# Attention scores on 32-row strips of the TensorE array instead of a block-diagonal Q

### Which function is being tuned?

```python
scale = HEAD_DIM ** (-0.5)
a = _layer_norm(audio_kv, ln_gamma, ln_beta)
Q = (hidden_states @ Wq.T).reshape(B, Tt, HEADS, HEAD_DIM).transpose(0, 2, 1, 3)
K = (a @ Wk.T).reshape(B, Ta, HEADS, HEAD_DIM).transpose(0, 2, 1, 3)
V = (a @ Wv.T).reshape(B, Ta, HEADS, HEAD_DIM).transpose(0, 2, 1, 3)
scores = jnp.einsum('bhtd,bhsd->bhts', Q, K) * scale
scores = jnp.where(mask, scores, jnp.float32(-jnp.inf))
attn = jax.nn.softmax(scores, axis=-1)
out = jnp.einsum('bhts,bhsd->bhtd', attn, V)
out = out.transpose(0, 2, 1, 3).reshape(B, Tt, D) @ Wo.T
return hidden_states + jnp.tanh(gate) * out
```

### What was edited?

The score product takes K and Q as they lie, each head on its own 32 rows of the array. Four heads go side by side and write four PSUM banks, one for each head; the three chunks lie in the columns of a bank. There are 36 matmuls of 100 columns for each group of heads in place of nine of 400. `ps_s` grows from three banks to four and `ps_w` shrinks from three to two; the waits follow. One semaphore step tells that a whole group is in PSUM, and a group begins when all of the last one is copied.

```diff
-        qblk_even = sb("qblk_even", [P, 2, G, HG, T], F32R)
+        q_h = sb("q_h", [P, 2, G, T], F32R)
+        q_l = sb("q_l", [P, 2, G, T], F32R)
...
-        ps_s = stack.enter_context(nc.psum_tensor("ps_s", [P, SC, 512], F32))
+        ps_s = stack.enter_context(nc.psum_tensor("ps_s", [P, HG, 512], F32))
...
-        ps_w = stack.enter_context(nc.psum_tensor("ps_w", [P, 3, 512], F32))
+        ps_w = stack.enter_context(nc.psum_tensor("ps_w", [P, 2, 512], F32))
...
+        def score_chunk(c):
+            return ps_s[:, :, c * T:(c + 1) * T]
...
+        NT_BANK, K_BANK, V_BANK, OUT_BANK = (0, 1, 0, 1), (0, 1, 0, 1), (0, 1, 1), 0
...
             def transposes(b, first, last_chunk):
                 pe.wait_ge(normed, b.n + 1)
                 for k in range(first, last_chunk + 1):
-                    u = U_NT + k
                     if not is_first(b):
-                        bank_free(b, u)
+                        if k == 0:
+
+                            pe.wait_ge(drained, UNITS * (b.n - 1) + 2 * DC + 1)
+                            if not (isinstance(b.n, int) and b.n < 3):
+                                pe.wait_ge(out_ready, b.n - 2)
+                        elif k == 1:
+                            pe.wait_ge(drained, UNITS * b.n)
+                        else:
+                            pe.wait_ge(drained, UNITS * b.n + k - 1)
...
             def scores(b, g):
                 if g == 0:
 
-                    pe.wait_ge(drained, UNITS * b.n + U_K + G)
+                    pe.wait_ge(drained, UNITS * b.n + 2 * DC)
                     pe.wait_ge(qblk_ready, b.n + 1)
+                if not (is_first(b) and g == 0):
+
+                    pe.wait_ge(s_kept, SC * (G * b.n + g))
+
                 for c in range(SC):
-                    if not (is_first(b) and g == 0):
-
-                        pe.wait_ge(s_kept, SC * (G * b.n + g - 1) + c + 1)
-                    at = slice(c * P, (c + 1) * P)
-                    split_product(ps_s[:, c, 0:GT], kTh[:, b.parity, g, at], kTl[:, b.parity, g, at],
-                                  qblk_h[b.parity][:, g], qblk_l[b.parity][:, g], True, True
-                                  ).then_inc(s_in_psum, 1)
+                    for q, k in ((q_h, kTh), (q_l, kTh), (q_h, kTl)):
+                        for j in range(HG):
+                            rows_j = slice(HEAD_DIM * j, HEAD_DIM * (j + 1))
+                            last = nc.tensor.matmul(ps_s[:, j, c * T:(c + 1) * T],
+                                                    k[rows_j, b.parity, g, c * P:(c + 1) * P],
+                                                    q[rows_j, b.parity, g],
+                                                    start=q is q_h and k is kTh, stop=k is kTl)
+                last.then_inc(s_in_psum, 1)
...
             def block_q_hi(b):
-                for j in range(HG):
-                    at = slice(HEAD_DIM * j, HEAD_DIM * (j + 1))
-                    nc.scalar.copy(qblk_h[b.parity][at, :, j], q_sb[at, :, bass.ds(b.n * T, T)]
-                                   ).then_inc(qblk_hi, 1)
+                nc.scalar.copy(q_h[:, b.parity], q_sb[:, :, bass.ds(b.n * T, T)]).then_inc(qblk_hi, 1)
...
+                act.wait_ge(s_in_psum, G * b.n + g + 1)
                 for c in range(SC):
-                    act.wait_ge(s_in_psum, SC * (G * b.n + g) + c + 1)
-                    nc.scalar.activation(probs[:, g, c], ps_s[:, c, 0:GT], ACT.Identity,
+                    nc.scalar.activation(probs[:, g, c].rearrange("p (j t) -> p j t", j=HG),
+                                         score_chunk(c), ACT.Identity,
                                          bias=mask_now[:, b.parity, c:c + 1]).then_inc(s_kept, 1)
...
-            nc.gpsimd.memset(qblk_even[:].bitcast(F32), 0.0).then_inc(qblk_zeroed, 1)
...
-            nc.gpsimd.memset(wqh[:].bitcast(F32), 0.0)
-            nc.gpsimd.memset(wql[:].bitcast(F32), 0.0).then_inc(qblk_zeroed, 1)
...
-            def block_q_lo(b, j):
-                at = slice(HEAD_DIM * j, HEAD_DIM * (j + 1))
-                dve.wait_ge(qblk_hi, HG * b.n + j + 1)
-                op = nc.vector.tensor_tensor(qblk_l[b.parity][at, :, j],
-                                             q_sb[at, :, bass.ds(b.n * T, T)],
-                                             qblk_h[b.parity][at, :, j], ALU.subtract)
-                if j == HG - 1:
-                    op.then_inc(qblk_ready, 1)
+            def block_q_lo(b):
+                dve.wait_ge(qblk_hi, b.n + 1)
+                nc.vector.tensor_tensor(q_l[:, b.parity], q_sb[:, :, bass.ds(b.n * T, T)], q_h[:, b.parity],
+                                        ALU.subtract).then_inc(qblk_ready, 1)
```

More of the change, by code:

```diff
@@ L75, in xattn_program @@
     VW = HEAD_DIM + 2
-    U_NT, U_K, U_OUT, U_V = 0, DC, 2 * DC, 2 * DC + 1
     UNITS = 2 * DC + SC
@@ L142, in xattn_program @@
         newton_b = sb("newton_b", [P, SC])
[L144 to L149, removed]
         probs_flat = probs[:].rearrange("p a c n -> p (a c n)")
@@ L162, in xattn_program @@
                   for i in range(2)]
-        ps_s = stack.enter_context(nc.psum_tensor("ps_s", [P, SC, 512], F32))
+        ps_s = stack.enter_context(nc.psum_tensor("ps_s", [P, HG, 512], F32))
         ps_av = stack.enter_context(nc.psum_tensor("ps_av", [P, 2, 512], F32))
-        ps_w = stack.enter_context(nc.psum_tensor("ps_w", [P, 3, 512], F32))
+        ps_w = stack.enter_context(nc.psum_tensor("ps_w", [P, 2, 512], F32))
         mask_bank = ps_av[:, 1]
-        q_banks = [[ps_s[:, 0], ps_s[:, 1], ps_s[:, 2], ps_w[:, 0]],
-                   [ps_w[:, 1], ps_w[:, 2], ps_av[:, 0], ps_av[:, 1]]]
+        q_banks = [[ps_s[:, 0], ps_s[:, 1], ps_s[:, 2], ps_s[:, 3]],
+                   [ps_w[:, 0], ps_w[:, 1], ps_av[:, 0], ps_av[:, 1]]]
+        def score_chunk(c):
+            return ps_s[:, :, c * T:(c + 1) * T]
+        NT_BANK, K_BANK, V_BANK, OUT_BANK = (0, 1, 0, 1), (0, 1, 0, 1), (0, 1, 1), 0
         def is_first(b):
@@ L176, in nT_bank @@
         def nT_bank(b, k):
-            return q_banks[0][k] if is_first(b) else ps_w[:, (U_NT + k) % 3]
+            return q_banks[0][k] if is_first(b) else ps_w[:, NT_BANK[k]]
         last_banks = [ps_av[:, 0], ps_av[:, 1], ps_s[:, 0], ps_s[:, 1]]
@@ L203, in out_bank @@
                 return ps_s[:, 2]
-            return ps_w[:, 0 if isinstance(b.n, int) and b.n == B - 2 else U_OUT % 3]
+            return ps_w[:, OUT_BANK]
         small_in = sem("small_in")
@@ L233, in xattn_program @@
         vb_ready = sem("vb_ready")
-        qblk_zeroed = sem("qblk_zeroed")
         pads_ready = sem("pads_ready")
@@ L386, in _ @@
                 nc.tensor.matmul(ps_s[:, 2, 0:P], ones[:], ones[:], start=True, stop=True)
-            def bank_free(b, u):
-                if not (isinstance(b.n, int) and UNITS * b.n + u - 2 <= 0):
-                    pe.wait_ge(drained, UNITS * b.n + u - 2)
             def transposes(b, first, last_chunk):
@@ L442, in k_projection @@
             def k_projection(b, g):
-                u = U_K + g
                 if is_first(b) and g < 2:
@@ L447, in k_projection @@
                 if g:
-                    pe.wait_ge(drained, UNITS * b.n + max(DC, u - 2))
+                    pe.wait_ge(drained, UNITS * b.n + DC + g - 1)
                 for k in range(DC):
                     if g == 0:
-                        pe.wait_ge(drained, UNITS * b.n + max(k + 1, u - 2))
-                    last = split_product(ps_w[:, u % 3, 0:S_EVEN],
+                        pe.wait_ge(drained, UNITS * b.n + max(k + 1, DC - 1))
+                    last = split_product(ps_w[:, K_BANK[g], 0:S_EVEN],
                                          wkh[:, k, g * P:(g + 1) * P], wkl[:, k, g * P:(g + 1) * P],
@@ L459, in v_projection @@
             def v_projection(b, c):
[L460 to L465, removed]
+                pe.wait_ge(drained, UNITS * b.n + 2 * DC + (-1, 0, 2)[c])
                 for k in range(DC):
                     at = slice(c * P, c * P + rows[c])
-                    last = split_product(ps_w[0:rows[c], u % 3, :], nTh[:, k, at], nTl[:, k, at],
+                    last = split_product(ps_w[0:rows[c], V_BANK[c], :], nTh[:, k, at], nTl[:, k, at],
                                          wvh[:, k], wvl[:, k], k == 0, k == DC - 1)
@@ L587, in step @@
                     if prev:
-                        pe.wait_ge(drained, UNITS * n.n + U_K + 2)
+                        pe.wait_ge(drained, UNITS * n.n + 2 * DC + 1)
                         out_projection(b.after(-1))
@@ L666, in keep_k_hi @@
                 act.wait_ge(k_in_psum, G * b.n + g + 1)
-                nc.scalar.activation(kTh[:, b.parity, g, 0:S], ps_w[:, (U_K + g) % 3, 0:S],
+                nc.scalar.activation(kTh[:, b.parity, g, 0:S], ps_w[:, K_BANK[g], 0:S],
                                      ACT.Identity, bias=k_bias[:, g:g + 1]).then_inc(k_hi, 1)
             def block_q_hi(b):
-                for j in range(HG):
```

(21 more changed lines are left out.)

### Where does the old version spend its time?

How to read it: one execution, slowest core, us unless ns; L and a number is a source line. 1 busy time by engine, 2 the same in 40 slices (tenths; PEclk the granted TensorE clock), 3 DMA queues, 4 the chain that set the end, 5 groups by cost and what they waited for, 6 DMA issues and landing times.

```text
span 574.3 us, 11952 instructions
## 1 busy us (share of the span) xinstructions
PE 561.0 (98%) x4255; PEld 490.2 (85%) x4255; DVE 478.6 (83%) x937; ACT 329.9 (57%) x561; POOL 112.7 (20%) x74
## 2 busy tenths in 40 slices
PE   8999998999999999999999999999999999999995
PEld 7999987879797988979797888979798888979784
DVE  4897696979889797979979797988979797987794
ACT  4664465655565665645565565645664575546562
POOL 2022221303131220303121220303121220313141
PEclk9999999999999999999999999999999999999997
DMA  8911100020020202011020202011020202000000
GB/s 269 354 33 52 53 1 2 15 80 18 17 84 1 81 14 81 15 45 51 14 81 0 81 14 80 15 34 62 8 88 0 81 14 80 15 25 21 6 29 28
DMA packets 16944, 29.33 MB, mean 51 GB/s; under 512 B 2924, under 2 KB 4972, under 8 KB 16920
## 3 DMA queue, kind: packets, MB, share of 16 engines
q1 hardware_dynamic: 16920, 29.01, 16.4%
HBM read 25.54 MB, written 3.46 MB: 50 GB/s over the span
## 4 chain that ended last, share of the span: by engine, by line
PE 57%; DVE 22%; issue 14%; ACT 4%; DMA 1%; POOL 1%; DVEq 1%; SPq 0%; POOLq 0%; ACTq 0%
PE ps_w L378 11%; PE ps_w L379 10%; PE ps_w L380 10%; DVE probs L956 6%; PE ps_s L378 5%; PE ps_s L380 5%; PE ps_s L379 5%; PE ps_av L500 5%; PE ps_w L400 3%; ACT probs L691 3%; DVE attnT L973 2%; DVE colmax L947 2%; DVE kTl L934 2%; DVE stats L795 2%; DVE colmax L951 2%
## 5 line engine op out<-in xcount | busy, mean ns | idle before, releaser
L778 POOL PARTITION_ALL_REDUCE rowmax<-colmax x64 | 102.2, 1596 | 411.5 <-DVE colmax L951 407.4
L686 ACT ACTIVATE probs<-ps_s,mask_now 128x400 f32<-128x400 f32 x192 | 107.1, 597 | 24.9 <-PE ps_s L380 23.7
L691 ACT ACTIVATE probs<-probs 128x1200 f32<-128x1200 f32 x64 | 77.1, 1205 | 71.2 <-DVE probs L956 71.2
L956 DVE TENSOR_TENSOR probs<-probs,rowmax 128x1200 f32<-128x1200 f32 x64 | 101.6, 1588 | 0.1
L378 PE MATMUL ps_w<-nTh,wkh 128*128 128x362 f32 x256 | 83.9, 328 | 0.3 <-issue 0.3
L379 PE MATMUL ps_w<-nTl,wkh 128*128 128x362 f32 x256 | 84.1, 329 | 0.0
L380 PE MATMUL ps_w<-nTh,wkl 128*128 128x362 f32 x256 | 83.6, 326 | 0.0
L378 PE MATMUL ps_w<-wvh,nTh 128*128 128x512 f32 (+1 forms) x192 | 78.3, 408 | 0.0
L500 PEld LDWEIGHTS ps_av<-probs,v_sb 128*33 128x33 f32 (+1 forms) x1344 | 56.6, 110 | 23.1 <-issue 13.5
L379 PE MATMUL ps_w<-wvl,nTh 128*128 128x512 f32 (+1 forms) x192 | 75.7, 394 | 0.0
L380 PE MATMUL ps_w<-wvh,nTl 128*128 128x512 f32 (+1 forms) x192 | 75.6, 394 | 0.0
(11 more groups left out here) (143 smaller groups left out, 1052.8 us busy)
## 6 DMA issues: line engine op xcount, KB each, us to landing
ctx_sb<-in_ctx SPq DMA_DIRECT2D x16, 512.0 KB, 4.1
ctx_sb<-in_ctx SPq DMA_DIRECT2D x16, 210.0 KB, 4.5
x_rows<-in_x SPq DMA_DIRECT2D x16, 200.0 KB
out_rows_dram<-x_rows SPq DMA_DIRECT2D x16, 200.0 KB
recip_bc<-recip_scratch SPq DMA_DIRECT2D x28, 100.0 KB, 2.1
v_sb<-in_xT SPq DMA_DIRECT2D x3, 800.0 KB, 7.8
probs<-in_wqT SPq DMA_DIRECT2D x4, 256.0 KB, 4.0
probs<-in_wvT SPq DMA_DIRECT2D x1, 1024.0 KB, 13.1
```

The source lines that it names most:

```text
L686: nc.scalar.activation(probs[:, g, c], ps_s[:, c, 0:GT], ACT.Identity, bias=mask_now[:, b.parity, c:c + 1]).then_inc(s_kept, 1)
L691: nc.scalar.activation(probs[:, g], probs[:, g], ACT.Exp, scale=scale).then_inc(probs_ready, 1)
L778: nc.gpsimd.partition_all_reduce(rowmax[:, g % 2], colmax[:, g % 2], P, bass.bass_isa.ReduceOp.max).then_inc(rowmax_ready, 1)
L956: nc.vector.tensor_tensor(probs[:, g], probs[:, g], rowmax[:, g % 2:g % 2 + 1].to_broadcast([P, SC, GT]), ALU.subtract).then_inc(shifted, 1)
```

### How long did it take before?

| | before |
|---|---|
| device time, median of 2 runs | 577.36 us (574.02 to 580.70) |
| profiled execution, its span | 574.3 us |
| TensorE matmul busy | 561.0 us, 98% |
| TensorE weight load busy | 490.2 us, 85% |
| VectorE busy | 478.6 us, 83% |
| ScalarE busy | 329.9 us, 57% |
| GpSimd busy | 112.7 us, 20% |
| granted clock, 70 to 525 us | 1.00 |

### What was predicted before the run?

The prediction took TensorE to bound the kernel: -2.8 us a batch for scores and +1.8 for waits, net -1.0, times 15 about -15, with perhaps 4 given back for switching, made 566 us, range 548 to 615.

### Faster or slower?

Slower: a run takes 5.2% more time than it did.

The changed kernel takes 606.80 us (median of 2 runs, 603.62 to 609.97) against 577.36 us: slower, ratio 1.0517 with a 95% interval of 1.032 to 1.0715. The profiled execution has a span of 607.9 us.

A forecast was written before the change was run, and what follows sets the result against it.

The forecast's parts named there:

- loads one after another: Rival in the score products: strip loads do not overlap, 3.35 us a group, about 700 us; slower by over 2% had 0.32.
- The TensorE bound: Whole kernel: TensorE's matmuls are busy 98% of the span, so only its stream and its new waits count.
- The strips' price: Score products: 93 ns a 128-column load, loads overlapping across four row strips, nine rounds about 1.0 us a group.
- the switch: Changing between whole array and strips, eight times a batch: gives back perhaps 4 us over the kernel.
- the 2.8 forecast: Score products: 0.7 us saved a group, 2.8 us a batch.
- The two waits: Before group 1's scores 1.2 us idle for group 0's copies; at the second transpose block 0.6 us for a bank.
- the sum: Per batch: -2.8 us for scores, +1.8 for waits, net -1.0; times 15 about -15, with perhaps 4 given back.
- the clock of 1.00: TensorE's granted clock, read as 1.00 in the profile of the kernel before, with batches 32.4 us apart.

### Why was the prediction wrong?

The prediction was 566 us with a range up to 615: a gain, where the kernel became 29 us slower. That 606.8 us lies inside the range is no credit to its reasoning: the only way to a slower kernel that it priced was another, loads one after another at about 700 us. The main cause of the loss is TensorE's granted clock, which falls from 1.00 to 0.50 (from 2.4 to 1.2 GHz) for some 3.4 us once in every batch that projects a next one (15 of 16), just after the second group of scores. While it is down, K products start 0.30 us apart for 0.16. The number that shows it: with nine idle-time matmuls that compute nothing put into the 0.90 us wait of each batch, and every wait, bank and strip product kept, the clock read 1.00 from the start to 525 us and the kernel took 578.9 us for 606.8, beside 575.9 us of the kernel before. The loss goes from 5.2% to 0.5%.

**The TensorE bound held.** The prediction said that only TensorE's stream and its waits count. VectorE lost 24 us of busy time and ScalarE 32 us, and the kernel became longer all the same; what it lost and got back can be told from TensorE's stream alone.

**The strips' price held; the switch was put too low.** The prediction took 93 ns as the price of loading 128 columns, expected strips to overlap their loads, and put nine rounds (of four strips each) at 1.0 us. Four strips with four loads of 128 columns take 0.11 us, 28 ns a product, and nine rounds 9 x 0.11 = 1.0 us. The group takes 1.14 us: 0.14 us more, at its two ends, where the array changes from whole to strips and back. The first whole-array product behind a group pays too: a K product at full clock takes 0.28 us from its start to the next for 0.165, some 0.1 us more. The prediction put all switching at 4 us; 64 groups at 0.14 + 0.1 us are about 15, an estimate from these rows. The score products saved 2.27 us a batch for the 2.8 forecast, and some 0.4 of that was lost again behind them. The Trainium skill (TensorE: Matmul & The Clock Gate, "The mechanism") says that a weight load overlaps with running matmuls when it goes to other rows of the array; the trace agrees, 28 ns for a strip product with its load against 93 for a whole-array transpose with a load of the same width. The rival that the prediction named, loads one after another at 3.35 us a group, did not come.

**The two waits held in size.** Foreseen: 1.2 and 0.6 us a batch. Measured: +1.19 us between the two groups of scores and +0.84 us at the transposes, of which 0.90 and 0.48 show as idle. The two terms together cost 2.03 us a batch for the 1.8 in the sum.

**The step that failed: the sum took the clock of 1.00 for given.** It read the granted clock in the trace of before, where TensorE is hardly idle in mid-kernel, and priced each new wait by its own length. By its terms as measured the balance would have been -2.27 for the scores, +2.03 for the waits and +0.4 for what follows each group (K products 4.18 us for 3.96, and 0.19 in the rest), together +0.2: 32.7 us a batch for 32.5, which is what the kernel shows when the clock is kept up. The clock put 1.5 us on top of each batch (5.70 us of K products for 4.18) and more at the end, where the last two batches stand 29.8 us apart for 26.7 with the longer wait filled. Of the 41 us between 566 and 606.8, then, 28 are the clock (606.8 - 578.9); the other 13 are about what the switch (some 15 us for 4) and the waits (0.23 us a batch more) come to. So without the clock's fall the forecast gain would still not have come.

**What makes it fall.** As far as these runs show, at this place it takes both parts of the change, the idle time and the strips. The old kernel with waits added in the same places, 0.57 and 0.85 us idle for 0.48 and 0.90, kept 1.00 there in all 15 steps and took 605.0 us; its score products use the whole array. With strip products in the wait in place of idle time the clock fell in 3 of 14 batches, 585.5 us. With whole-array products there it fell in none. So what lowers the clock here, by these runs, is the stretch of each batch in which idle time and strip products follow each other; how much each counts was not measured apart. Strips are no condition for every fall: the old kernel with added waits fell once, to 0.57 for 4 us at the end of the first batch, behind a single wait of 1.71 us, while the old kernel with 0.57 and 0.49 us idle kept 1.00 behind the same wait. The Trainium skill (TensorE: Matmul & The Clock Gate, "What's actually happening") describes a gate in front of the array that sets the clock to one of two levels by how busy TensorE has recently been; the trace agrees on the two levels, 1.00 and 0.51.

**What stays open.** Three of the kernels, the one with the longer wait filled, the one filled with strips and the old one with 0.57 and 0.85 us idle, rest on one run each; that filling keeps the clock up was repeated with both waits filled (4 runs, 582.3 us). Why the clock fell in 3 batches of the strip-filled kernel and not in the others is not known. Handing the banks over chunk by chunk, which would take the 0.90 us wait away, was not tried: all four banks hold parts of all three chunks, so that ScalarE would read a bank that TensorE is writing.

### What carries over to other kernels?

When a change puts short waits and narrow products into a stream that kept TensorE full, look at the granted clock after them, not only at the waits: here 1.4 us of idle time with 2.3 us of strip products beside it cost another 1.5 us a batch in the products behind them. A wait that can't be removed can be filled; nine unused whole-array matmuls in each 0.90 us wait gave back 28 us. Count also what another PSUM layout takes away: the scores took a fourth bank from the other stages, and each group had to wait until all of the last one was copied. The two waits that came of it cost 2.0 us a batch where the products saved 2.3.

### What was not expected of the hardware?

Products on 32 rows and 128 columns ran at 28 ns each, loads included, four side by side, for 93 ns of a whole-array transpose with a load of that width. Changing between whole array and strips cost 0.14 us in each group of 36 and some 0.1 us in the product behind it. In the changed kernel the clock fell in mid-kernel with idle stretches of 0.48 and 0.90 us and strip products between and behind them, while 0.57 and 0.85 us of idle time around whole-array score products left it at 1.00 in the same place. When it fell, TensorE had already been busy again for 1.1 us (group 1's scores, 271.51 to 272.65 us), so the slow products are not the ones beside the wait.
